# Window attention block on one core: x1 kept in image order, one output transpose, no second scaling on GpSimd, MLP lag of twelve

**Profile.** One profiled execution on the slowest core, in us unless ns is written; L12 is line 12 of the kernel. 1 busy time (PEld: TensorE's weight loads), 2 busy tenths in 40 slices (PEclk: granted clock), 3 DMA queues, 4 the chain that ended last, 5 costly groups with the idle time before them and its releaser, 6 DMA issues.

```text
span 1086.4 us, 30059 instructions
## 1 busy us (share of the span) xinstructions
PE 959.6 (88%) x11162; PEld 495.4 (46%) x11162; DVE 894.3 (82%) x1897; ACT 723.7 (67%) x1073; POOL 838.6 (77%) x1097
## 2 busy tenths in 40 slices
PE   2899999999999999999999999999848889887860
PEld 1455555555555555555555555555523222222210
DVE  1699999999999999999999999999851577776766
ACT  0566666666766666666666666666537989888860
POOL 4588888888888888888888888888830477677777
PEclk9999999999999999999999999999987988889875
DMA  5222222222222222222222222222113567777654
GB/s 46 51 48 80 61 66 68 75 63 64 82 61 63 71 74 62 65 82 61 65 66 78 62 66 74 68 64 73 42 40 117 167 204 220 217 224 219 201 171 155
DMA packets 80532, 104.19 MB, mean 96 GB/s; under 512 B 33764, under 2 KB 35204, under 8 KB 80388
## 3 DMA queue, kind: packets, MB, share of 16 engines
q1 hardware_dynamic: 62420, 85.37, 27.7%
q0 software_dynamic: 17584, 16.90, 5.5%
q10 hardware_dynamic: 384, 0.00, 0.0%
HBM read 51.04 MB, written 34.28 MB: 79 GB/s over the span
## 4 chain that ended last, share of the span: by engine, by line
PE 49%; DVE 12%; issue 12%; ACT 11%; DMA 8%; POOL 6%; SPq 1%; POOLq 0%; DVEq 0%; ACTq 0%
PE bank L274 14%; DMA placed<-root_scratch 8%; PE bank L339 6%; PE bank L331 6%; PE bank L294 6%; PE bank L317 5%; PE bank L324 5%; DVE PT L407 4%; ACT r_a L394 4%; DVE smax L456 4%; ACT r_a L396 4%; POOL m_y L701 3%; PE bank L612 2%; POOL placed L697 2%; PE bank L620 1%
## 5 line engine op out<-in xcount | busy, mean ns | idle before, releaser
L541 POOL TENSOR_SCALAR placed<-kn,const_sb 128x512 f32<-128x512 f32 x512 | 343.0, 692 | 7.9 <-DVE kn L498 7.9
L274 PE MATMUL bank<-placed,PT 128*32 128x144 f32 x4096 | 152.6, 289 | 22.1 <-DVE PT L407 6.0
L519 POOL TENSOR_TENSOR o_sum<-OT 128x256 f32<-128x256 f32 x128 | 94.0, 734 | 99.9 <-DVE OT L439 99.9
L274 PEld LDWEIGHTS bank<-placed,PT 128*32 128x32 f32 x4096 | 116.4, 110 | 86.3 <-issue 59.8
L641 ACT ACTIVATE placed<-bank,fc_b 128x1024 f32<-128x1024 f32 x128 | 135.4, 1114 | 13.3 <-PE bank L612 13.0
L294 PEld LDWEIGHTS bank<-placed,qm 128*32 128x32 f32 x4096 | 104.0, 109 | 80.1 <-issue 80.1
L294 PE MATMUL bank<-placed,qm 128*32 128x128 f32 x4096 | 138.4, 276 | 0.0
L612 PE MATMUL bank<-m_x,w 32*128 32x512 f32 x512 | 111.7, 732 | 17.8 <-DMA m_x<-x_scratch 9.3
L530 POOL TENSOR_SCALAR qm<-qn,rows_scale 128x512 f32<-128x512 f32 x128 | 88.2, 701 | 26.6 <-DVE qn L486 23.1
L664 DVE TENSOR_SCALAR placed<-bank,fc_b 128x512 f32<-128x512 f32 x64 | 46.5, 727 | 65.8 <-PE bank L620 65.8
L428 DVE TENSOR_TENSOR On<-bank,rdenm 128x256 f32<-128x256 f32 x256 | 94.4, 408 | 2.3
(11 more groups left out here) (106 smaller groups left out, 1890.3 us busy)
## 6 DMA issues: line engine op xcount, KB each, us to landing
X<-x SPq DMA_DIRECT2D x64, 256.0 KB, 2.8
placed<-v_sb SPq DMA_DIRECT2D x512, 32.0 KB, 2.0
x_scratch<-x SPq DMA_DIRECT2D x64, 256.0 KB, 2.2
m_x<-x_scratch SPq DMA_DIRECT2D x64, 256.0 KB, 4.4
placed<-root_scratch POOLq DMA_DIRECT2D x64, 256.0 KB, 6.1
y<-Y SPq DMA_DIRECT2D x64, 256.0 KB, 4.3
root_scratch<-root SPq DMA_DIRECT2D x11, 64.0 KB
const_sb<-constants SPq DMA_DIRECT2D x1, 639.5 KB
```

Of the source, the lines that this page charges most:

```text
L274: mm = nc.tensor.matmul(bank[32 * g:32 * g + 32, 6 + n // 2, (n % 2) * VW:(n % 2 + 1) * VW], PT[:, st * 128 + g * 32:st * 128 + g * 32 + 3 ...
L519: nc.gpsimd.tensor_tensor(o_sum[:, half * 256:(half + 1) * 256].rearrange("p (w n) -> p w n", n=N), o[:, 0], o[:, 1], ALU.add).then_inc(S[ ...
L541: last = nc.gpsimd.tensor_scalar(kblk[:, v % 2, :, j * N:(j + 1) * N], kn[:, v % 2, :].rearrange("p (w m) -> p w m", m=N), cst["c_mask_row ...
```

**Timings so far.**

- time, median of 3: 1093.18 us (1084.83 to 1096.35)
- profiled execution: time, span: 1088.28 us, 1086.4 us
- busy share PE, DVE, ACT, POOL: 88%, 82%, 67%, 77%
- mean granted TensorE clock: 0.948
- 400 to 780 us (attention): PE, DVE, ACT, POOL busy of 380 us: 372.6, 355.0, 258.7, 326.7 us
- 840 to 1050 us (MLP): DMA engines' share, by stretches: 0.55 to 0.79
- granted clock in those stretches: 0.74 to 0.95
- loads of the roots into m_r: 64 of 256 KB, 6.1 us from issue to landing

**Computes.**

```python
xs = jnp.roll(x, (-8, -8), axis=(1, 2))
xw = xs.reshape(B, nWh, 4, nWw, 4, C).transpose(0, 1, 3, 2, 4, 5).reshape(B * nW, 16, C)
q, k, v = (xw @ qkv_w.T + qkv_b)          # split into 4 heads of 8
qn, kn = q / |q|, k / |k|
attn = softmax(qn @ kn.T * exp(min(logit_scale, log 100)) + bias + mask)
a = roll_back(unwindow((attn @ v) @ proj_w.T + proj_b))
x = x + layernorm(a, norm1_g, norm1_b)                    # x1
h = gelu(x @ fc1_w.T + fc1_b) @ fc2_w.T + fc2_b
x = x + layernorm(h, norm2_g, norm2_b)                    # y
```

**Modification.** x1 is written in the image's order: GpSimd's addition reads ln_z and xT with the window index innermost (a step of 16 elements) and writes x1 straight. The output transpose is then one instruction over 512 columns. The scaling of the second norm moves into VectorE's multiplication (one scalar_tensor_tensor), and its shift (B2) is put into x1 by the first norm's shift; fc1's bias is reduced by w1 x B2 at setup to make up for it. GpSimd's `tensor_scalar` of the second norm is gone. The multiplication lags twelve steps behind fc1, not ten, and the roots are loaded ten steps behind, not eight. The MLP's functions are rewritten over a plain step number t.

```diff
-MLP_UNROLL = 18
+F_RING, X_RING = 18, 18
 GROUP = 6
-MLP_LAG = 10
+MLP_LAG = 12
 MLP_LEAD = 4
-ROOT_LAG = 8
+ROOT_LAG = 10
...
-                nc.gpsimd.tensor_scalar(ln_z[:, :], ln_t[:, :], chan[:, G1:G1 + 1], chan[:, B1:B1 + 1],
+                nc.gpsimd.tensor_scalar(ln_z[:, :], ln_t[:, :], chan[:, G1:G1 + 1], x1_shift[:, 0:1],
                                         ALU.mult, ALU.add).then_inc(S["z_done"], 1)
...
-                nc.gpsimd.tensor_tensor(x1[:, u, :], ln_z[:, :], xT[:, (v - 3) % ATTN_UNROLL, :], ALU.add
-                                        ).then_inc(S["x1_ready"], 1)
+                natural = lambda b: b.rearrange("p (i w s r) -> p i s r w", i=TILES, s=WS, r=WS)
+                nc.gpsimd.tensor_tensor(x1[:, u, :].rearrange("p (i s r w) -> p i s r w", i=TILES, s=WS, r=WS), natural(ln_z[:, :]),
+                                        natural(xT[:, (v - 3) % ATTN_UNROLL, :]), ALU.add).then_inc(S["x1_ready"], 1)
...
-            if on(t, MLP_LAG):
-                w = (v - MLP_LAG) % 3
-                wait(eng, f"r_in{w}", 16 * (MLP_UNROLL // 3 * k + (v - MLP_LAG) // 3 + 1))
-                wait(eng, "mz_done", t - MLP_LAG - 1)
-                nc.vector.tensor_tensor(m_t[:, (v - MLP_LAG) % 2, :], m_f[:, (v - MLP_LAG) % MLP_UNROLL, :], m_r[:, w, :],
-                                        ALU.mult).then_inc(S["mt_done"], 1)
-            if on(t, MLP_LAG + 1):
-                u = (v - MLP_LAG - 1) % 2
-                wait(eng, "my_done", t - MLP_LAG)
-                wait(eng, f"y_out{u}", 16 * pair(k, v, MLP_LAG + 1, MLP_UNROLL))
-                for i in range(TILES):
-                    last = nc.vector.transpose(
-                        Y[:, u, i * 128:(i + 1) * 128],
-                        m_y[:, u, i * 128:(i + 1) * 128].rearrange("p (w s r) -> p s r w", s=WS, r=WS))
-                last.then_inc(S["y_ready"], 1)
...
+            s = t - MLP_LAG
+            if 0 <= s < STEPS:
+                wait(eng, f"r_in{s % 3}", 16 * (s // 3 + 1))
+                wait(eng, "my_done", s - 1)
+                nc.vector.scalar_tensor_tensor(m_t[:, s % 2, :], m_f[:, s % F_RING, :], chan[:, G2:G2 + 1],
+                                               m_r[:, s % 3, :], ALU.mult, ALU.mult).then_inc(S["mt_done"], 1)
+            s = t - MLP_LAG - 1
+            if 0 <= s < STEPS:
+                wait(eng, "my_done", s + 1)
+                wait(eng, f"y_out{s % 2}", 16 * (s // 2))
+                nc.vector.transpose(Y[:, s % 2, :], m_y[:, s % 2, :]).then_inc(S["y_ready"], 1)
...
+            s = t - ROOT_LAG
+            if 0 <= s < STEPS:
+                m, n = s // GROUP, s % GROUP
+                wait(eng, f"root_out{m % 3}", 16 * (m // 3 + 1))
+                wait(eng, "mt_done", s - 2)
+                eng.dma_start(m_r[:, s % 3, :],
+                              root_dram[m % 3, GROUPS * n:GROUPS * n + GROUPS, :].unsqueeze(1).broadcast_to([GROUPS, C, COLS])
+                              ).then_inc(S[f"r_in{s % 3}"], 16)
...
-                wait(eng, "mt_done", t - MLP_LAG + 1)
-                wait(eng, "my_done", t - MLP_LAG)
-                carrier(eng)
-                nc.gpsimd.tensor_scalar(m_z, m_t[:, u, :], chan[:, G2:G2 + 1], chan[:, B2:B2 + 1],
-                                        ALU.mult, ALU.add).then_inc(S["mz_done"], 1)
-                wait(eng, "mz_done", t - MLP_LAG + 1)
-                wait(eng, "y_ready", t - MLP_LAG - 1)
-                nc.gpsimd.tensor_tensor(m_y[:, u, :], m_z, m_x[:, (v - MLP_LAG) % MLP_UNROLL, :], ALU.add
+            s = t - MLP_LAG
+            if 0 <= s < STEPS:
+                wait(eng, "mt_done", s + 1)
+                wait(eng, "y_ready", s - 1)
+                nc.gpsimd.tensor_tensor(m_y[:, s % 2, :], m_t[:, s % 2, :], m_x[:, s % X_RING, :], ALU.add
                                         ).then_inc(S["my_done"], 1)
...
+            nc.tensor.matmul(bank[:, 1, 2:3], w_src[:, 3 * C:3 * C + HIDDEN], chan_in[:, B2:B2 + 1], **one)
...
+            nc.vector.tensor_tensor(x1_shift[:, :], bank[:, 0, B1:B1 + 1], chan[:, B2:B2 + 1], ALU.add)
+            nc.vector.tensor_tensor(fc1_b[:, :], fc1_b[:, :], bank[:, 1, 2:3], ALU.subtract)
```

More of the change, by code:

```diff
@@ L139, in window_block @@
         proj_b, fc2_b = sb("proj_b", [128, 1]), sb("fc2_b", [128, 1])
+        x1_shift = sb("x1_shift", [128, 1])
         ls_in, ls = sb("ls_in", [HEADS, 1]), sb("ls", [128, 1])
@@ L181, in mlp_buf @@
             return placed[:, first * COLS:(first + n) * COLS].rearrange("p (u n) -> p u n", n=COLS)
-        m_x, m_f = sb("m_x", [128, MLP_UNROLL, COLS]), mlp_buf(MLP_UNROLL)
+        m_x, m_f = sb("m_x", [128, X_RING, COLS]), mlp_buf(F_RING)
         hid = mlp_buf(2 * GROUPS)
         m_sq, m_r, m_t = mlp_buf(2), mlp_buf(3), mlp_buf(2)
-        m_z = mlp_buf(1)[:, 0, :]
         m_y = sb("m_y", [128, 2, COLS])
@@ L201, in window_block @@
             x_in0 x_in1 k_placed v_in0 v_in1
-            m_in0 m_in1 m_in2 m_in3 m_in4 m_in5 sp_passed h_ready gelu_done f_ready f_copied msq_ready fold_done log_done root_ready
-            root_out0 root_out1 root_out2 r_in0 r_in1 r_in2 pool_passed mt_done mz_done my_done y_ready y_out0 y_out1""".split()
+            m_in0 m_in1 m_in2 m_in3 m_in4 m_in5 h_ready gelu_done f_ready f_copied msq_ready fold_done log_done root_ready
+            root_out0 root_out1 root_out2 r_in0 r_in1 r_in2 pool_passed mt_done my_done y_ready y_out0 y_out1""".split()
         S = {n: sem(n) for n in names}
@@ L562, in window_block, with group_due @@
         f_bank, var_bank = bank[:, 6, :], bank[:, 7, 0:128]
[L564 to L577, removed]
+        def group_due(t):
+            s = t - 2
+            return s // GROUP if 0 <= s < STEPS and (s % GROUP == GROUP - 1 or s == STEPS - 1) else None
@@ L579, in mlp_loads @@
+        def mlp_loads(eng, t):
+            s = t + MLP_LEAD
+            if 0 <= s < STEPS:
+                if s == 0:
                     wait(eng, "x1_stored0", 16 * (STEPS // 2))
                     wait(eng, "x1_stored1", 16 * (STEPS // 2))
[L581 to L586, removed]
@@ L587, in mlp_loads @@
-            if roots_due(t, v):
-                m = group_of(k, v, 2)
-                q = (v - 2) // GROUP % 3
-                wait(eng, "root_ready", m + 1)
-                if isinstance(t, int):
-                    wait(eng, "mt_done", GROUP * (m - 1))
-                eng.dma_start(root_dram[q].rearrange("x (j n) -> j x n", n=128), root[:, q, :]).then_inc(S[f"root_out{q}"], 16)
-            if on(t, MLP_LAG + 1):
-                u = (v - MLP_LAG - 1) % 2
-                wait(eng, "y_ready", t - MLP_LAG)
-                eng.dma_start(y_steps[bass.ds(t - MLP_LAG - 1, 1)].rearrange("o p f -> (o p) f"), Y[:, u, :]
-                              ).then_inc(S[f"y_out{u}"], 16)
@@ L601, in mlp_pe @@
[L601 to L604, removed]
+                wait(eng, "my_done", s + 1 - X_RING)
+                wait(eng, "h_ready", 2 * (s - 5))
+                eng.dma_start(m_x[:, s % X_RING, :], x1_dram[bass.ds(s, 1)].rearrange("o p n -> (o p) n")
+                              ).then_inc(S[f"m_in{s % 6}"], 16)
+            m = group_due(t)
+            if m is not None:
+                wait(eng, "root_ready", m + 1)
+                wait(eng, "mt_done", GROUP * (m - 2))
+                eng.dma_start(root_dram[m % 3].rearrange("x (j n) -> j x n", n=128), root[:, m % 3, :]
+                              ).then_inc(S[f"root_out{m % 3}"], 16)
@@ L605, in mlp_pe @@
+            s = t - MLP_LAG - 1
+            if 0 <= s < STEPS:
+                wait(eng, "y_ready", s + 1)
+                eng.dma_start(y_steps[bass.ds(s, 1)].rearrange("o p f -> (o p) f"), Y[:, s % 2, :]
+                              ).then_inc(S[f"y_out{s % 2}"], 16)
+        def mlp_pe(eng, t):
+            if t < STEPS:
+                wait(eng, f"m_in{t % 6}", 16 * (t // 6 + 1))
                 for p in range(2):
-                    if isinstance(t, int) and t == 0 and p == 1:
+                    if t == 0 and p == 1:
@@ L611, in mlp_pe, with mlp_act @@
                     for g in (2 * p, 2 * p + 1):
-                        mm = nc.tensor.matmul(h_pair(2 * v + p)[:, g % 2, :], w1[32 * g:32 * g + 32, :],
-                                              m_x[32 * g:32 * g + 32, v % MLP_UNROLL, :], start=True, stop=True)
+                        mm = nc.tensor.matmul(h_pair(2 * t + p)[:, g % 2, :], w1[32 * g:32 * g + 32, :],
+                                              m_x[32 * g:32 * g + 32, t % X_RING, :], start=True, stop=True)
                     mm.then_inc(S["h_ready"], 1)
-            if on(t, 1):
-                wait(eng, "gelu_done", 2 * t)
-                wait(eng, "f_copied", t - 1)
+            s = t - 1
+            if 0 <= s < STEPS:
+                wait(eng, "gelu_done", 2 * (s + 1))
+                wait(eng, "f_copied", s)
                 for g in range(GROUPS):
```

(89 more changed lines are left out.)

7 lines of the change are left out of this document (removed).

**Outcome.** New time over old: 0.9844, so faster.

| | before | after |
|---|---|---|
| time, median | 1090.62 us (4 runs) | 1074.61 us (1071.88 to 1077.04, 4 runs) |
| ratio after to before, 95% interval | | 0.9844 (0.9808 to 0.9879) |
| span of the profiled execution | 1086.4 us | 1070.0 us |
| mean granted TensorE clock | 0.948 | 0.955 |

The account below looks back on a forecast made before the run. Attention was taken as bound by TensorE, the MLP by several engines in turn, the last 30 us by GpSimd, root loads and VectorE. 1093 + 2 - 8 - 1, and a little for lower VectorE load, gave 1085 us, 8 in 10 within 1068 to 1102.

Parts of the forecast that it names:

- The lag of twelve: MLP body: two more steps between a root's store and its load remove GpSimd's wait of 3.6 us in a group.
- Attention: The 64 attention steps: the slower strided x1 addition is mostly absorbed by GpSimd's idle time; +2 us, between 0 and +5.
- The way to slower: Attention: strided addition over 2.8 us, each step waits 0.4 us more, 26 us in all, 1110 us; slower by over 1%: 0.19.
- MLP body: ScalarE's stretch from about 820 to 1053 us: shorter waits and less work a step save 8 us, between 0 and 15.
- the loop of load, multiplication and addition over three buffers of roots: MLP body: three steps take about 9.9 us, without the scaling 9.1, or 3.0 a step.
- half of ScalarE's wait for the copy: MLP body: half of 28 us idle ahead of the square comes from TensorE's lower clock after table loads and stays.
- The saving on the loop: MLP body: dropping GpSimd's scaling cuts three steps from about 9.9 to 9.1 us; part of the -8 us together.
- the two other savings: MLP body: GpSimd's wait of 3.6 us in a group goes, and VectorE gives back about 0.7 us a step.
- VectorE's gain from one transposition for four: MLP body: one transposition replacing four gives back 4 x 362 - 710 ns, about 0.7 us a step.
- The end: Tail paced by GpSimd: 12 steps at 2.6 us against 10 at 3.0; 0 to -2 us, -1 in the sum.

**Why the prediction was right in direction and half the size.**

**The main cause.** Between two table loads VectorE and GpSimd had more work in a step than ScalarE, and now have less. Before, a step took VectorE 0.73 (copy of f) + 0.90 (multiplication) + 1.22 us (four transposes, back to back) = 2.85 us, and GpSimd 0.70 + 0.77 + 1.27 us and gaps = 2.9 us. ScalarE needs 2.52 us a step with the Gelu table in place (936.22 to 938.74 us in the changed kernel, from gelu to gelu). After, VectorE takes 0.74 + 0.76 + 0.71 = 2.21 us and GpSimd 1.97 us. Over a whole group, table loads included, ScalarE was the busiest of the three before as well (170.8 us busy of the nine full groups' 198.6, VectorE 139.0, GpSimd 138.9); what the other two lacked was the room to catch up within a group once they were late.

VectorE's instructions are in one order, so a late multiplication or transposition delayed the copy of f, and with it ScalarE's square and TensorE's fc2. In the nine full groups of six steps, which shrank from 198.6 to 179.3 us, ScalarE's wait for the copy fell from 22.8 us (26 times) to 6.1 us (6 times), 16.7 of the 19.3 us. By the timeline 13.3 of the 22.8 us stood at copies that VectorE made right behind its transposes, and 9.5 us at copies for which VectorE had itself waited for TensorE; after, 1.8 and 4.3 us.

The runs show it for the parts. With the window order and the four transposes alone put back, the kernel took 1084.25 us (0.9934 of before), and with GpSimd's scaling alone put back 1081.81 us (0.9916), against 1074.61 us changed (0.9844). With neither of the two in, and only the longer lags put into the old kernel, it took 1087.71 us (0.9952, interval 0.9922 to 0.9982). The two parts that shorten the step carry most of the gain. The comparison of steps tells the direction but not the size: with the scaling back GpSimd stood at 2.9 us a step again, which should have made groups of 21.5 us or more, and they took 20.7 us. Part of the gain may also pass through TensorE's clock, whose mean in the nine groups rose from 0.88 to 0.92 of 2.4 GHz; no run separates the two.

**The lag of twelve: right mechanism, no net value in the changed kernel.** The prediction said that two steps more between a root's store and its load take away GpSimd's wait for the store. They do: 57.2 us in ten waits became 34.3 us, all of it the wait for the first store. But the changed kernel with the lags of ten and eight again took 1072.72 us, no slower than the 1074.61 us with twelve and ten (ratios to before 0.985 and 0.9844). The longer lag shortened nine groups by 9.6 us, and the last group and the end were 6.6 us longer, since two more steps stood behind the last root. The prediction had written down that cost for the end, but not that it would cancel the lag's gain. Put into the old kernel alone, the same lags were worth 0.5%.

**Attention: +2 us predicted, +2.9 us seen, but not from the addition.** The prediction took x1's strided addition on GpSimd as half as much again to twice as long, and mostly absorbed by GpSimd's idle time. It went from 1.27 to 2.03 us. The Trainium skill, in "GPSIMD Engine Reference", section "Performance pitfalls for Q7 kernels", gives about +50% for reads with a step over 8 bytes. The trace, at steps of 64 bytes, has +60%, and the measured value counts. It was absorbed: GpSimd's idle time ahead of the head additions fell from 99.9 to 39.9 us. With the contiguous addition back, the first table load of the MLP came at 845.2 us against 845.1 us, so the 2.9 us to before (842.1 us) come from something else or are scatter; other kernels with the strided addition had it at 843.1 and 843.7 us. This stays open, and it is luck that the +2 us came near. The way to slower, an addition of over 2.8 us, was far off.

**MLP body: -8 us predicted (0 to -15), -19.3 us measured. This step failed, by size.** Two judgments made it small. First, the loop of load, multiplication and addition over three buffers of roots, 9.1 us for three steps, was taken as the pace that would be left, 3.0 us a step. But that is 18.2 us for six steps, less than the 18.8 us of the changed kernel's best group and the 19.9 us of its mean, in which ScalarE's two table loads and its Ln and Exp are included. It was slack, not a bound: VectorE's idle time behind the loads even rose, from 30.2 to 36.6 us, while the body shrank; with four buffers of roots and three of y it was 8.0 us, and the groups, at 20.2 us, were no shorter. Second, half of ScalarE's wait for the copy was given to TensorE's lower clock after each table load, and was to stay. As a share that was near (9.5 of 22.8 us), but more than 60% of the whole wait went, 28.1 to 10.8 us, and of this share too more than half. Two sums were off as well. The saving on the loop, 9.9 to 9.1 us for three steps, is 0.27 us a step or 14 us over 54 steps, and -8 us was written for it and the two other savings together. And VectorE's gain from one transposition for four was counted as 4 x 362 - 710 ns, 0.7 us; the four overlap and take 1.22 us (78.3 us over 64), so it is 0.5 us. The work of VectorE and GpSimd in a step should have been compared with ScalarE's 2.52 us: both stood above it, and both came to stand below.

**The end: -1 us predicted (0 to -2), +0.5 us measured.** The predicted 2.6 us a step was measured (2.60, before 2.95), and two more steps took it back. The loop of the three loaded roots was named as what paces the end, which is half of the truth. With four buffers of roots the wait for loads vanished, but VectorE waited 49 us for the stores of y, over two buffers, and the time was 1075.47 us. With a third buffer of y as well it was 1066.15 us, 0.9795 of before (0.9759 to 0.9831), and the end 27.7 us at 2.18 us a step.

**The whole.** 1085 us were predicted and 1074.61 us measured: inside the range of 1068 to 1102, in the direction forecast, and twice the gain. The likeliest outcome by the prediction's chances, within 1% (0.43), did not come; faster by over 1% had 0.38.

**What to carry to other kernels.**

In a pipeline of engines that each go through their own order, set each engine's work of one step beside that of the engine that should lead, for the stretch in which the leader isn't interrupted. Who stands above it can't catch up after a delay and is what to shorten. How much that gives is set by the whole group, table loads included, where the leader may be the busiest already; a latency loop, too, counts only by what it leaves waiting there. A longer lag that hides a wait in the body is paid for in steps behind the last one; see both before counting it as a gain. When the wait named last is taken away and nothing moves, look for the next ring of the same depth.

**What the runs showed of the hardware.**

- GpSimd's addition of two float32 tiles of 128x512 took 1.27 us with unit steps and 2.03 us with both inputs read in steps of 64 bytes.
- A multiplication of two SBUF tiles on VectorE took 0.68 us at best and 1.51 us at worst in the body of the kernel before, 0.90 us in the mean, where GpSimd was busy 138 of 198 us. The 36 of 64 that began while a computing instruction of GpSimd ran took 1.07 us in the mean, the 28 others 0.69 us at most. In the timeline one that took 1.22 us began 0.66 us before GpSimd's addition ended (931.45, and 930.85 + 1.26). The Trainium skill, in "GPSIMD Engine Reference", section "Specifications", names contention with VectorE instructions that have two SBUF inputs, and these rows agree. With the scaling gone the instruction in this place took 0.76 us, and 2 of 64 began beside GpSimd's work.

```profile
930.85 1.26 POOL L701 TENSOR_TENSOR m_y<-placed,m_x 128x512 f32<-128x512 f32 x1
931.45 1.22 DVE L670 TENSOR_TENSOR placed<-placed 128x512 f32<-128x512 f32 x1
```

- A small multiplication of the attention (128x64, both inputs in SBUF) came down with it, though GpSimd was busier: 0.481 us before, 0.330 us after, and 0.541 us with the window order back. That its place against GpSimd's work had shifted, and decides more than GpSimd's total, is a guess that no run tests. The attention's pace didn't follow.
- Four transposes of 128 columns with a strided source took 1.22 us back to back, one of 512 columns 0.71 us.
